# Hiding the other 64-token block in layer B's first scores: by the mask matmul, or by two contracted rows

**Profile.** The page is one execution under the profiler, slowest core; times in us unless marked ns, Lnnn a source line. Parts: engine busy times, 40 slices in busy tenths (PEclk is TensorE's granted clock), DMA queues, the critical chain, the costliest instruction groups (busy, mean ns, idle before and its releaser), DMA issues.

```text
span 159.5 us, 3183 instructions; the slowest of 8 cores (156.7 to 159.5 us)
## 1 busy us (share of the span) xinstructions
PE 145.3 (91%) x1185; PEld 98.7 (62%) x1186; DVE 90.0 (56%) x199; ACT 60.0 (38%) x137; POOL 56.3 (35%) x109
## 2 busy tenths in 40 slices
PE   6787999959789999999999669989999999999893
PEld 2324445837456676777885557979965446886471
DVE  1335498865955888853369990742255652033463
ACT  3205366371355426567600303052210247841310
POOL 1144089565664115763005933530005332000400
PEclk9998888875888888888888657888888888888887
DMA  5999628995371940019993000034761000000001
GB/s 159 191 306 303 115 50 226 271 209 150 88 229 56 241 175 2 6 18 339 311 268 134 0 4 0 0 92 110 191 170 33 6 6 2 7 4 0 0 0 66
DMA packets 12737, 18.10 MB, mean 113 GB/s; under 512 B 1818, under 2 KB 7842, under 8 KB 12466
## 3 DMA queue, kind: packets, MB, share of 16 engines
q1 hardware_dynamic: 10690, 14.38, 33.6%
q10 hardware_dynamic: 2032, 3.52, 7.8%
HBM read 12.06 MB, written 0.26 MB: 77 GB/s over the span
## 4 chain that ended last, share of the span: by engine, by line
PE 67%; issue 12%; DVE 6%; DMA 6%; SPq 3%; POOL 2%; ACT 2%; POOLq 0%
PE ps_pool L726 16%; PE ps_pool L761 8%; PE ps_pool L717 8%; PE ps_pool L792 7%; PE ps_pool L708 5%; PE ps_pv L843 5%; PE ps_pool L817 5%; DMA x<-tokens 4%; PE ps_pool L796 4%; PE ps_pool L820 3%; PE ps_pool L922 2%; DMA qt_a<-nmt 2%; PE ps_pool L900 2%; POOL ln_rstd L1092 1%; DVE ln_stats L1170 1%
## 5 line engine op out<-in xcount | busy, mean ns | idle before, releaser
L1256 DVE TENSOR_REDUCE pm<-ps_pool 128x2 f32<-128x512 f32 (+1 forms) x36 | 24.3, 690 | 11.5 <-PE ps_pool L796 11.1
L1062 ACT ACTIVATE pt<-ps_pool 128x512 f32<-128x512 f32 x36 | 20.3, 595 | 13.5 <-PE ps_pool L820 13.0
L717 PE MATMUL ps_pool<-w_qkv,xt 128*128 128x512 f32 x32 | 16.9, 678 | 1.3 <-ACT xt L965 1.3
L1092 POOL TENSOR_TENSOR ln_rstd<-ln_rstd,neg_half 128x1 f32<-128x1 f32 x7 | 5.3, 751 | 33.4 <-DVE ln_rstd L1174 18.9
L1118 POOL CAST nms<-pm 128x8 bf16<-128x8 f32 (+1 forms) x16 | 3.7, 228 | 33.0 <-DVE pm L1256 28.9
L761 PEld LDWEIGHTS ps_pool<-xt,w_qkv 128*128 128x128 f32 x96 | 13.2, 223 | 1.7 <-issue 1.5
L761 PE MATMUL ps_pool<-xt,w_qkv 128*128 128x128 f32 x96 | 13.4, 308 | 0.7 <-issue 0.7
L843 PE MATMUL ps_pv<-pt,v 128*17 128x128 f32 (+1 forms) x384 | 13.8, 272 | 0.0
L796 PE MATMUL ps_pool<-masks 128*128 128x256 bf16 (+1 forms) x36 | 13.0, 360 | 0.0
L792 PE MATMUL ps_pool<-kt_a,qt_a 102*128 102x128 bf16 (+1 forms) x64 | 10.8, 281 | 1.9 <-issue 1.9
L820 PE MATMUL ps_pool<-masks 128*128 128x256 bf16 (+1 forms) x36 | 12.5, 346 | 0.0
(11 more groups left out here) (150 smaller groups left out, 300.7 us busy)
## 6 DMA issues: line engine op xcount, KB each, us to landing
w_qkv<-wqkv SPq DMA_DIRECT2D x6, 512.0 KB, 8.4
w_qkv<-wnext SPq DMA_DIRECT2D x2, 1024.0 KB, 11.9
kt_a<-pieces_t SPq DMA_DIRECT2D x12, 128.0 KB, 3.7
qt_a<-pieces_t SPq DMA_DIRECT2D x12, 128.0 KB, 4.8
kt_b<-pieces_t SPq DMA_DIRECT2D x12, 128.0 KB, 2.4
w_qkv<-wfirst SPq DMA_DIRECT2D x4, 256.0 KB, 5.5
w_out<-wout ACTq DMA_DIRECT2D x1, 1024.0 KB, 8.2
w_base<-wbase ACTq DMA_DIRECT2D x1, 1024.0 KB, 8.7
```

Source lines behind the costliest of these rows:

```text
L717: ins = pe.matmul(bank(*unit), a[:, c, :], w[:, c, :], start=c == 0, stop=c == KC - 1)
L1062: nc.scalar.activation(pt[:, k % PT_RING, :], bank("st", l, t, n), ACT.Exp, scale=HD ** -0.5).then_inc(S["exp"], 1)
L1256: nc.vector.tensor_reduce(pm[:, unit_no[(l, t)], columns * n:columns * (n + 1)], bank("s", l, t, n).rearrange("p (j k) -> p j k", j=column ...
```

**Timings so far.**

| what | us |
|---|---|
| median of 3 runs | 163.15 (162.93 to 164.02) |
| the profiled execution, its own time | 161.35 |
| span of its slowest core | 159.5 (the eight: 156.7 to 159.5) |
| TensorE matmuls busy | 145.3, 91% of the span |
| VectorE busy | 90.0, 56% |
| ScalarE busy | 60.0, 38% |
| GpSimd busy | 56.3, 35% |
| granted TensorE clock, mean | 0.805 to 0.822 of full speed over the cores |
| all first-score masks (L796), both layers | 13.0 in 36 matmuls |
| layer A's first-score products (L792, 102 rows) | 10.8 in 64 matmuls |

**Computes.**

```python
x = x + attn_a(layernorm(x), ...)      # 32 heads, ALiBi, causal over 256 tokens
x = x + ffn(layernorm(x), ...)         # base product + top-2 of 8 low-rank experts
x = x + attn_b(layernorm(x), ...)      # below
x = x + ffn(layernorm(x), ...)

def attn_b(x, Wq, bq, Wk, bk, Wv, bv, Wo, bo):      # b 4, l 256, h 32, hd 16
    q, k, v = ((x @ W.T + c).reshape(b, l, h, hd).transpose(0, 2, 1, 3) for W, c in ...)
    scores = einsum('bhqd,bhkd->bhqk', q, k) / sqrt(hd)
    scores = where(tril(ones((l, l), bool)), scores, -inf)
    out = einsum('bhqk,bhkd->bhqd', softmax(scores), v)
    return out.transpose(0, 2, 1, 3).reshape(b, l, d) @ Wo.T + bo
```

**Modification.** The contraction of layer B's first scores grows from 96 rows to 98. In the two new rows the keys hold -2^100 where the key lies in a block after the core's own block of that tile and 0 elsewhere, one row for each tile, and the queries hold 1 in the row of their tile and 0 in the other. The mask matmul, which covered all 128 keys of the tile, now covers the 64 keys of the own block, as two matmuls, each on its own column half of TensorE with 64 of the identity's columns as weights. The second scores contract 101 rows instead of 99 and keep their mask. The constant rows of layer B are loaded by two transfers instead of one.

```diff
--- before.py
+++ after.py
@@ -43,7 +43,8 @@
 SB_ALIGN = 32
 OWN = P // 2
 ALIBI = SLOTS * HD
-PEAK = (ALIBI + 6, ALIBI)
+HIDE = 2
+PEAK = (ALIBI + 6, ALIBI + HIDE)
 ROWS = (PEAK[A] + 3, PEAK[B] + 3)
 GROUPS = 4
 GH = H // GROUPS
@@ -445,7 +446,7 @@
     return order, bank_of, began
 
 
-def build(nc, x_in, c_ident, c_tri, c_masks, c_rows_k, c_rows_q, wfirst, wnext, wqkv, wout, wbase, wgate, wlow, rows, c_bias, c_bias_row, c_chunk_of, out):
+def build(nc, x_in, c_ident, c_tri, c_masks, c_rows_k, c_rows_q, c_tiles_q, wfirst, wnext, wqkv, wout, wbase, wgate, wlow, rows, c_bias, c_bias_row, c_chunk_of, out):
     plan, bank_of, _ = order_of_work()
 
 
@@ -674,7 +675,8 @@
                 if name == "wo":
                     sp.dma_start(w_out[:, B, half], by_chunk(wout[B], half)).then_inc(wo_in[B], 16)
                 elif name == "rows":
-                    sp.dma_start(strips(kt[B][PEAK[B]:ROWS[B]]), apart(c_rows_k[PEAK[A] - ALIBI:])).then_inc(F["rows_in_b"], 16)
+                    sp.dma_start(strips(kt[B][ALIBI:ROWS[B]]), apart(c_rows_k[ROWS[A] - ALIBI:])).then_inc(F["rows_in_b"], 16)
+                    sp.dma_start(strips(qt[B][ALIBI:PEAK[B]]), apart(c_tiles_q)).then_inc(F["rows_in_b"], 16)
                 else:
                     sp.dma_start(w_qkv[:, B, name, half], by_chunk(wqkv[B, name], half)).then_inc(w_in[(B, name)], 16)
 
@@ -688,7 +690,7 @@
             sp.dma_start(chunk_of[:, :].bitcast(U16), c_chunk_of).then_inc(F["chunk_of_in"], 16)
             sp.dma_start(w_qkv[:, A, 2], wnext[2 - Q]).then_inc(w_in[(A, 2)], 16)
             sp.dma_start(masks[:, :, :].bitcast(U16), c_masks).then_inc(F["masks_in"], 16)
-            sp.dma_start(strips(kt[A][ALIBI:ROWS[A]]), apart(c_rows_k)).then_inc(F["rows_in"], 16)
+            sp.dma_start(strips(kt[A][ALIBI:ROWS[A]]), apart(c_rows_k[0:ROWS[A] - ALIBI])).then_inc(F["rows_in"], 16)
             sp.dma_start(strips(qt[A][ALIBI:PEAK[A]]), apart(c_rows_q)).then_inc(F["rows_in"], 16)
             does = {"spread": spread, "peak_rows": peak_rows, "late": late}
             for step in plan:
@@ -781,7 +783,7 @@
                     for i in range(t + 1):
                         pe.wait_ge(spread_in[(l, i, K)], 16 * SLOTS)
                     pe.wait_ge(spread_in[(*queries_of(l, t), Q)], 16 * SLOTS)
-                    pe.wait_ge(F["rows_in"], 16 * 2) if l == A else pe.wait_ge(F["rows_in_b"], 16)
+                    pe.wait_ge(F["rows_in"], 16 * 2) if l == A else pe.wait_ge(F["rows_in_b"], 16 * 2)
                     pe.wait_ge(F["masks_in"], 16)
                 wait_bank_free(pe, ("s", l, t, n))
                 per, columns, keys = heads_per_bank(l, t), columns_per_bank(l, t), (t + 1) * P
@@ -793,8 +795,15 @@
                               kt[l][0:PEAK[l], 0:t + 1, h, :], start=e < beside, stop=False, skip_group_check=True,
                               **({"tile_position": (0, side)} if l == B else {}))
 
-                pe.matmul(dst[:, :, keys - P:], eye, mask_s[l][t].rearrange("p (j k) -> p j k", j=1).broadcast_to([P, columns, P]),
-                          start=False, stop=True, skip_group_check=True).then_inc(S["s"], 1)
+                mask = mask_s[l][t].rearrange("p (j k) -> p j k", j=1).broadcast_to([P, columns, P])
+                if l == B:
+                    first = keys - P + own(t).start
+                    for side in (0, OWN):
+                        ins = pe.matmul(dst[side:side + OWN, :, first:first + OWN], eye[:, side:side + OWN], mask[:, :, own(t)],
+                                        start=False, stop=True, skip_group_check=True, tile_position=(0, side))
+                    ins.then_inc(S["s"], 1)
+                    return
+                pe.matmul(dst[:, :, keys - P:], eye, mask, start=False, stop=True, skip_group_check=True).then_inc(S["s"], 1)
 
             def peak_turn(l, t, g):
                 pe.wait_ge(*done("peak_pieces", l, t, g))
@@ -1408,7 +1417,8 @@
     slope = (1.0 / np.power(np.float32(2.0), m)).astype(np.float32)
     slopes = pieces(slope * np.float32(HD ** 0.5))
     pos = positions.astype(np.float32)
-    rows_k = np.zeros((ROWS[A] - ALIBI, 2, H, P), np.float32)
+    rows_k = np.zeros((ROWS[A] - ALIBI + ROWS[B] - ALIBI, 2, H, P), np.float32)
+    tiles_q = np.zeros((HIDE, H, 2, OWN), np.float32)
     rows_q = np.zeros((PEAK[A] - ALIBI, 2, H, P), np.float32)
     for i in range(3):
         rows_q[i] = slopes[i][None, :, None]
@@ -1416,12 +1426,16 @@
         rows_q[3 + i] = -pos[:, None, :]
         rows_k[3 + i] = slopes[i][None, :, None]
     rows_k[PEAK[A] - ALIBI:] = -1.0
+    for t, p in enumerate(positions):
+        rows_k[ROWS[A] - ALIBI + t] = 0.0
+        rows_k[ROWS[A] - ALIBI + t, t] = np.where(p > p[own(t)].max(), -(2.0 ** 100), 0.0)
+        tiles_q[t, :, t] = 1.0
 
     def strip(rows):
         return np.pad(rows.reshape(len(rows), -1, STRIP), ((0, 0), (0, 0), (0, GAP)))
 
     tri = np.broadcast_to(np.tril(np.full((E, E), -(2.0 ** -126), np.float32), -1)[None], (P, E, E))
-    return ident, tri, bits(np.stack(masks, 1)), strip(bits(rows_k)), strip(bits(rows_q))
+    return ident, tri, bits(np.stack(masks, 1)), strip(bits(rows_k)), strip(bits(rows_q)), strip(bits(tiles_q))
 
 
 def by_piece():
```

**Estimate beforehand.** The prediction took TensorE to bound the kernel in layer B: 1.04 us of mask columns plus 0.7 to 1.1 us of switches, less perhaps 0.2 us, about 1.6 us saved; 163.15 - 1.6 = 161.5 us, range 160.5 to 163.3.

**Effect.** The edit saved 1.5% of the run time.

The kernel after took 159.88 us (median of 4 runs, 159.58 to 160.91), the kernel before 163.59 us beside it (median of 4). The ratio is 0.985, with a 95% interval of 0.981 to 0.989: 1.5% faster, or 2.5 us by the ratio. The interval is wide because runs of one kernel lie over 1 us apart. The quotient of the two medians alone would be 0.977, or 3.7 us, which lies outside that interval.

What follows compares the result with a forecast made beforehand.

Steps and rivals of the forecast that it cites:

- TensorE bounds the kernel there: From layer B's first scores to its last tail, TensorE waits only 0.3 us, so time spared there moves the end.
- The columns: Layer B's first-score masks stream half as long: 4 early banks save 0.13 us each, 8 late 0.065, together 1.04 us.
- the two halves run side by side: Both mask matmuls of a bank overlap on TensorE, so an early mask streams in 0.13 us, a late one in 0.065.
- The switches: Changes between half-array and whole-array products inside and between layer B's first-score banks vanish: some 6 to 10 at 0.11 us.
- The give-back: A bank's reduction takes 0.70 us against its new 0.52 us, so maxima gain less than TensorE: perhaps 0.2 us lost.
- The two more rows and their transfers: Two more contracted rows in layer B's first scores, loaded long before use, should add nothing.
- The strongest way to the other side: Mask halves run in sequence with two weight loads, and added transfers delay products: 165 us; slower by over 1%, chance 0.08.

**Why the prediction came true in direction, and which terms were off.**

The main cause of the measured gain of 2.5 us (ratio 0.985, 0.981 to 0.989) is that TensorE, which waits for nothing there, gets through the stretch of layer B's first scores (from their first head product to the reduction of their last bank, with the other products in between) in 11.3 us instead of 13.8, on each of the eight cores. About 1.05 us of this is mask columns no longer streamed, and about 1.46 us is changes between products on half of the array's columns and products on all of them that no longer happen. With the two rows added and the mask's columns halved, but the mask left on the whole array, the stretch was 12.8 us and the kernel 1.0% faster (0.6 to 1.5%); with only the mask's placement changed, 12.4 us and 0.9% faster (0.5 to 1.3%). The two savings in the stretch add up to the whole, 2.51 us.

- That TensorE bounds the kernel there, and that what it is spared moves the end: right. The work from the start of the last reduction to the end took 27.2 us before and 27.3 after, and TensorE's one stop, of 0.3 us, stayed the same.
- The columns, forecast at 1.04 us: right. An early mask went from 0.37 to 0.24 us and a late one from 0.24 to 0.17 with the columns halved and the placement kept, 1.05 us over the stretch.
- That the two halves run side by side: right. Two matmuls of 512 columns on the two halves took 0.26 us, the time of one.
- The switches, forecast at "0.7 to 1.1 us": right in kind, too small. They measured 1.46. The step that went wrong is the reading of a bank's eight head products, where "1,024 together, take 0.38 us" was taken as the pace of products side by side. Their pace is 0.26 us, and the other 0.13 is the entry from a whole-array product. So a bank paid twice, 0.13 in and 0.11 out, and each of five following banks was spared both: 12 x 0.11 + 5 x 0.13, less 0.22 + 2 x 0.11 at three places where a whole-array product comes next, is 1.53 us.
- The give-back, forecast at "perhaps 0.2 us": nothing came. VectorE's two reductions of a pair take 1.29 us against 0.8 us of products, but other products, mostly 1.0 us and more, stand behind each pair, and VectorE had caught up and waited for TensorE again ahead of the second pair (0.63 us) and of the last bank (0.39 us).
- The two more rows and their transfers "should add nothing": in the stretch they add nothing (13.85 us with them, 13.84 without). With the rows alone the kernel measured 0.994 and 0.992 of before, the kernel before against itself 0.997 (0.993 to 1.001). Whether the rows save something elsewhere stays open. That they cost something is unlikely, since both measurements, of 0.991 to 0.998 and 0.988 to 0.997, lie under 1; but the kernel before came out 0.3% under itself, so a cost of a tenth of a per cent is not excluded.
- The strongest way to the other side, halves in sequence and late transfers, for 165 us: it did not occur. The pair takes 0.13 us (early), and TensorE shows no wait for a transfer.
- The sum of 1.6 us saved was 0.9 too small (its own terms, 1.04 and 0.7 to 1.1 less 0.2, add up to 1.5 to 1.9, and the low end was taken), and both misses, the switches and the give-back, went the same way, so nothing cancelled. The predicted 161.5 us was too high: 0.985 of 163.15 us is 160.7, inside the range of 160.5 to 163.3, while the median of the runs themselves, 159.88 us beside 163.59, lies under it.

**What to carry to other kernels.**

Where an engine has no idle time, count what it does between two kinds of work as well as the work: here each change between half-array and whole-array bf16 matmuls took 0.11 to 0.13 us (0.22 ahead of f32 products), and placing a small mask matmul like its neighbours was worth more (1.46 us) than halving its columns (1.05 us). To price such a step, compare the same products behind a neighbour of their own kind and behind one of the other kind; the mean over a bank hides the difference. And where runs of one kernel scatter by 1 us, the length of the changed stretch in the trace tells 0.1 us apart, which the spans do not.

**What the runs showed of the hardware.**

Products on the two column halves streamed 1,024 columns in 0.26 us, twice the rate of one whole-array product (512 in 0.26 us), at a granted clock of 0.81 of the upper level of 2.4 GHz. The change of placement showed as a weight load that starts only with its own matmul (118.80 us for both in the kernel before). The price follows the length of the load that is left in the open: 0.22 us ahead of the three f32 value products (1.01 against 0.79), whose load takes 0.22 us; 0.11 us ahead of whole-array bf16 products (0.37 against 0.26), whose load takes 0.10; and 0.13 us ahead of the head products (0.39 against 0.26), whose loads take 0.11 to 0.13 each. A load for an unchanged placement started 0.06 to 0.13 us ahead of its matmul in the kernel after, on the column halves, and 0.12 ahead in the kernel before, on the whole array. That the exposed load is all of the price is read from these rows; no run isolated it.

Where a core's granted clock was higher, the same stretch was shorter: in one execution of the kernel with the rows alone it took 13.84 to 13.85 us on six cores, at a granted clock of 0.81 there, and 12.29 us on two that had the full clock, 1.00. That is 11% less time for 23% more clock.
